# Edge groups of a graph layer: transposed one-hot rows made by a compare on broadcast destinations

### What does this kernel compute?

```python
h = (x_flat @ W_gat).reshape(M, HEADS, NUM_EXPERTS)          # 4 heads, 4 experts
a_src = (h * att_src).sum(-1);  a_dst = (h * att_dst).sum(-1)
e = leaky_relu(a_src[src] + a_dst[dst], negative_slope=0.2)
ee = exp(e - segment_max(e, dst)[dst])
alpha = ee / (segment_sum(ee, dst)[dst] + 1e-16)
agg = segment_sum(h[src] * alpha[:, :, None], dst) + b_gat   # scores for the top-2 experts
```

### What does the change do?

The destinations, transposed once, are written to DRAM as one long line of int16. For each group ScalarE's queue issues a DMA that reads 1152 of them and broadcasts them to all 128 partitions. VectorE compares them with its partition's node (tensor_scalar, is_equal), which gives the transposed one-hot rows (OT) directly, two groups ahead. The PE transposes and the ACT copies of each group are gone. The 27 score matmuls of group g + 1 run within group g, into one of two banks, and read their block from a table; the output, the weights and the moving operand now have addresses that depend on g. Og is still made, now for the same group, between the first and the second value part. The last pair of groups beyond the end is no longer gathered. In the setup, ACT copies the turned destinations to int16 and eight DMAs write them out.

```diff
 # setup
+            for u in range(TURN):                                       # ScalarE
+                act.wait_ge(turned_dst, u + 1)
+                act.activation(line[u], pR[:, 4 * (u % 2):4 * (u % 2) + 4, :].rearrange("p a b -> p (a b)"), ACT.Copy).then_inc(line_made, 1)
+            for u in range(TURN):                                       # SyncE
+                sp.wait_ge(line_made, u + 1)
+                sp.dma_start(dst_line[u * T * P:(u + 1) * T * P].rearrange("(k c p) -> c k p", k=4, c=P),
+                             line[u].rearrange("c (k p) -> c k p", k=4)).then_inc(line_out, 16)
...
 # ScalarE, each group
+            def load_row_dst(g):
+                col = act.value_load(pair_col[0:1, bass.ds(g >> 1, 1)], min_val=0, max_val=COLS + PAD - PT) + (g % 2) * GT
+                act.dma_start(row_dst[:, bass.ds(g % 2, 1), :], dst_line[bass.ds(col * P, GT * P)].unsqueeze(0).unsqueeze(0).broadcast_to([P, 1, GT * P])).then_inc(row_dst_in, 16)
...
                 def group(g):
-                    copy(AG, g, "T8", OTf[:, 8 * P:GT * P], OT8, (TG, "T8"))
-                    copy(AG, g, "next_T", OTf[:, 0:8 * P], OTp, (TG, "next_T"))
+                    act.wait_ge(row_dst_in, 16 * (g + 3))
+                    act.sem_inc(passed, 1)
+                    act.wait_ge(VG.sem, VG.at(g - 1, "OT_after_next"))
+                    act.sem_inc(passed, 1)
+                    load_row_dst(g + 3)
...
 # TensorE, each group
+            def dstscore(g):
+                block = pe.value_load(pair_blk[0:1, bass.ds(g >> 1, 1)], min_val=0, max_val=NB - 1)
+                for k in range(GT):
+                    for part in range(3):
+                        m = pe.matmul(d8[:, bass.ds(g % 2, 1), k * 8:(k + 1) * 8].rearrange("p o f -> p (o f)"),
+                                      OT[:, bass.ds(g % 2, 1), k * P:(k + 1) * P].rearrange("p o e -> p (o e)"),
+                                      dm3[:, bass.ds(block, 1), part, :].rearrange("p o f -> p (o f)"),
+                                      start=(part == 0), stop=(part == 2))
+                return m
...
                     pe.wait_ge(VG.sem, VG.at(g - 1, "weights"))
-                    pe.transpose(OT8, og(g)[:, 8, :], identb[:, :]).then_inc(TG.sem, 2 if first else 1)
+                    pe.wait_ge(VG.sem, VG.at(g - 1, "OT_after_next"))
+                    dstscore(g + 1).then_inc(TG.sem, 2 if first else 1)
                     if not first:
                         pe.wait_ge(VG.sem, VG.at(g - 1, "parts"))
                         sums_of(g - 1, q).then_inc(TG.sem, 1)
-                    pe.wait_ge(AG.sem, AG.at(g, "T8"))
-                    for k in range(GT):
-                        for part in range(3):
-                            m = pe.matmul(d8[:, k * 8:(k + 1) * 8], OT[:, k, :],
-                                          dm3[:, bass.ds(block, 1), part, :].rearrange("p o f -> p (o f)"),
-                                          start=(part == 0), stop=(part == 2))
-                    m.then_inc(TG.sem, 1)
-                    pe.wait_ge(VG.sem, VG.at(g - 1, "onehot_after_next"))
-                    transposed_rows(g + 1).then_inc(TG.sem, 1)
...
 # VectorE, each group
+            def onehot_columns(g):
+                return vec.tensor_scalar(OT[:, bass.ds(g % 2, 1), :].rearrange("p o e -> p (o e)"), row_dst[:, bass.ds(g % 2, 1), :].rearrange("p o e -> p (o e)"),
+                                         pair_base[:, bass.ds(g >> 1, 1)], None, op0=ALU.is_equal)
...
-                    vec.wait_ge(TG.sem, TG.at(g, "dstscore"))
+                    vec.wait_ge(TG.sem, TG.at(g - 1, "next_dstscore"))
...
-                    vec.tensor_tensor(value(0), rows[:, :, 1:6], weight[:, :].unsqueeze(2).broadcast_to([P, GT * H0, 1 + E0]), ALU.mult).then_inc(ring_freed, 1)
-                    vec.wait_ge(ring_freed, g + RING + 1)
+                    cg.count(vec.tensor_tensor(value(0), rows[:, :, 1:6], weight[:, :].unsqueeze(2).broadcast_to([P, GT * H0, 1 + E0]), ALU.mult))
+                    onehot_rows(g).then_inc(ring_freed, 1)
+                    cg.wait(vec)
                     do(cg, vec.tensor_tensor(value(1), value(0), high(0), ALU.subtract))
+                    vec.wait_ge(ring_freed, g + RING + 1)
                     vec.tensor_tensor(value(2), value(1), high(1), ALU.subtract).then_inc(VG.sem, 1)
-                    vec.wait_ge(ring_filled, g + 3)
-                    onehot_rows(g + 2).then_inc(VG.sem, 1)
+                    vec.wait_ge(row_dst_in, 16 * (g + 3))
+                    onehot_columns(g + 2).then_inc(VG.sem, 1)
```

More of the change, by code:

```diff
@@ L12 @@
 I32 = mybir.dt.int32
+I16 = mybir.dt.int16
 U32 = mybir.dt.uint32
@@ L31 @@
 NEG = 9e15
-OGS = 4
+OGS = 2
 FAR = 1e30
@@ L111, in program @@
     sorted_dst = nc.dram_tensor("sorted_dst", (P, COLS + PAD), F32, kind="Internal").ap()
+    dst_line = nc.dram_tensor("dst_line", ((COLS + PAD) * P,), I16, kind="Internal").ap()
     node_rows = nc.dram_tensor("node_rows", (M, PW), F32, kind="Internal").ap()
@@ L163, in program @@
             wl.append((w[name], a[name]))
-        spare = [sb("spare0", [P, COLS + NP]), sb("spare1", [P, COLS + PAD])]
+        spare = [sb("spare0", [P, COLS + NP + 56]), sb("spare1", [P, COLS + PAD])]
         filters = lambda k: spare[0][:, k * T:(k + 1) * T].rearrange("p (f m) -> p f m", f=FC)
@@ L175, in program @@
         iota = sb("iota", [P, P], BF16)
+        iota_rel = sb("iota_rel", [P, P], BF16)
+        line_pad = sb("line_pad", [P, PAD], I16)
         onesb = sb("onesb", [P, P], BF16)
@@ L187, in program @@
         adjc = sb("adjc", [P, Q, P], I32)
-        words = sb("words", [P, GT * P // 2])
+        words = sb("words", [P, GT * P])
         parts = sb("parts", [P, 2 * NB])
@@ L200, in program @@
         tabs = sb("tabs", [P, NP], I32)
-        pair_col, tile_expert = tabs[0:1, :], tabs[64:65, 0:NTAB]
+        pair_col, pair_blk, tile_expert = tabs[0:1, :], tabs[32:33, :], tabs[64:65, 0:NTAB]
         tile_base, region_end = tabs[96:97, 0:NTAB], tabs[96:97, NTAB:NTAB + E1]
@@ L220, in program @@
         yb = sb("yb", [P, Q, E0, P])
-        stage = spare[0][:, 3688:3688 + 2 * GT * PW].rearrange("p (h o k w) -> p h o k w", h=2, o=1, k=GT)
+        stage = spare[0][:, 3768:3768 + 2 * GT * PW].rearrange("p (h o k w) -> p h o k w", h=2, o=1, k=GT)
         gidx = sb("gidx", [P, 2, GT], U32)
         ring_dst = sb("ring_dst", [P, RING, GT])
-        OTf = words[:, :].bitcast(BF16)[:, 0:GT * P]
-        OT = OTf.rearrange("p (k e) -> p k e", k=GT)
+        OT = words[:, :].bitcast(BF16).rearrange("p (o e) -> p o e", o=2)
+        row_dst = spare[0][:, 2104:2104 + GT * P].bitcast(I16).rearrange("p (o e) -> p o e", o=2)
+        line = [t[:, k * T // 2:(k + 1) * T // 2].bitcast(I16) for t in (bufA, bufB, bufC, bufD) for k in range(2)]
         pairw = sb("pairw", [P, GT * H0, 2])
@@ L230, in program @@
         listed = [spare[0][:, 2104 + t * Q * (ROW + 2):2104 + (t + 1) * Q * (ROW + 2)].rearrange("p (q w) -> p q w", q=Q) for t in range(2)]
-        xr = spare[0][:, 3176:3176 + T]
-        mkb = spare[0][:, 4200:4200 + T // 2].bitcast(BF16)
+        xr = spare[0][:, 3256:3256 + T]
+        mkb = spare[0][:, 4280:4280 + T // 2].bitcast(BF16)
         negb = parts[:, :].bitcast(BF16)
@@ L304, in program @@
         pR = psG[:, :].rearrange("p (a b) -> p a b", b=P)
[L305 to L308, removed]
+        sums = p5[:, 0:Q * 3 * VW]
+        d8 = psG[:, :].rearrange("p (o c) -> p o c", o=2)[:, :, 0:GT * 8]
         pS0, pS1 = (pS[:, 4 * k:4 * k + 4, :].rearrange("p a b -> p (a b)") for k in range(2))
@@ L328, in program @@
         reduced_dst = sem("reduced_dst")
+        line_made = sem("line_made")
+        line_out = sem("line_out")
+        row_dst_in = sem("row_dst_in")
         pairs_ready = sem("pairs_ready")
@@ L386, in program @@
         AE = Steps(sem("scalar_e"), [f"{s}{e}" for e in range(E0) for s in ("gelu0_", "gelu1_", "y")], first=0)
-        VG = Steps(sem("vector_g"), ["weights", "parts", "onehot_after_next"])
-        TG = Steps(sem("tensor_g"), ["T8", "sums_of_last", "dstscore", "next_T"])
-        AG = Steps(sem("scalar_g"), ["T8", "next_T"])
+        VG = Steps(sem("vector_g"), ["weights", "parts", "OT_after_next"])
+        TG = Steps(sem("tensor_g"), ["next_dstscore", "sums_of_last"])
         qs = range(Q)
@@ L504, in _ @@
                 wait(gidx_in[h], 16 * turns + 16)
+            sp.wait_ge(VD.sem, VD.at(NCH - 1, "agg"))
+            wait(row_dst_in, 32 * turns + 48)
             for c in range(NCH):
@@ L751, in _ @@
             act.activation(dargs, dargs, ACT.Exp).then_inc(d_exp, 1)
-            act.wait_ge(TG.sem, TG.at(-1, "next_T"))
-            act.activation(OTf[:, 0:8 * P], OTp, ACT.Copy).then_inc(AG.sem, AG.n)
+            def load_row_dst(g):
+                col = act.value_load(pair_col[0:1, bass.ds(g >> 1, 1)], min_val=0, max_val=COLS + PAD - PT) + (g % 2) * GT
```

(89 more changed lines are left out.)

1 line of the change is left out of this document (added).

### What does the profiler show before the change?

One profiled execution on the slowest core, in us unless ns is written; L12 is line 12 of the kernel. 1 busy time (PEld: TensorE's weight loads), 2 busy tenths in 40 slices (PEclk: granted clock), 3 DMA queues, 4 the chain that ended last, 5 costly groups with the idle time before them and its releaser, 6 DMA issues.

```text
span 6080.3 us, 110284 instructions
## 1 busy us (share of the span) xinstructions
PE 4336.4 (71%) x28700; PEld 3095.7 (51%) x28701; DVE 3572.8 (59%) x10075; ACT 2464.3 (41%) x4956; POOL 2880.7 (47%) x2892
## 2 busy tenths in 40 slices
PE   2777687874267777777777777777777777729994
PEld 1555455553145555555555555555555555417773
DVE  8888888875346656655655665665665565512223
ACT  1545555552133433443443443443344343414441
POOL 0000000000777775666566566566566566765552
PEclk8888888877566767776776776776677677769997
DMA  3010000003222322222222222222222222234447
GB/s 104 35 35 28 34 28 34 28 33 69 35 37 34 43 34 29 38 31 29 38 32 29 38 31 29 35 34 29 29 38 32 29 37 55 81 97 142 140 139 219
DMA packets 462756, 315.31 MB, mean 52 GB/s; under 512 B 168766, under 2 KB 397422, under 8 KB 461950
## 3 DMA queue, kind: packets, MB, share of 16 engines
q0 software_dynamic: 91712, 67.57, 11.2%
q1 hardware_dynamic: 270126, 183.79, 10.6%
q10 hardware_dynamic: 100624, 60.96, 3.8%
HBM read 187.57 MB, written 95.43 MB: 47 GB/s over the span
## 4 chain that ended last, share of the span: by engine, by line
PE 38%; DVE 29%; issue 13%; ACT 9%; POOL 5%; DVEq 4%; DMA 2%; SPq 1%; ACTq 0%; POOLq 0%
PE pS L1087 4%; PE p L1289 4%; DVE spare L1330 4%; PE p L1099 4%; PE pS L931 3%; POOL xslot L615 3%; ACT big L785 2%; PE psG L1282 2%; PE pS L1282 2%; PE p L943 2%; PE p L1059 2%; DVE X L1732 2%; PE psG L1031 2%; POOL spare L606 2%; DVE nb_ L1361 1%
## 5 line engine op out<-in xcount | busy, mean ns | idle before, releaser
L606 POOL DMA_INDIRECT spare<-node_rows,gidx x2322 | 2329.2, 1003 | 1244.5 <-issue 669.8
L1330 DVE TENSOR_TENSOR spare<-spare 128x2048 f32<-128x2048 f32 (+1 forms) x442 | 749.0, 1744 | 34.4 <-ACT spare L650 27.4
L591 POOL PARTITION_ALL_REDUCE gmall<-gmx x1 | 2.3, 2312 | 1419.6 <-DVE gmx L1507 1419.6
L1059 PE MATMUL p<-dm,words 128*128 (+1 forms) x6912 | 242.7, 168 | 557.4 <-ACT words L642 553.8
L1059 PEld LDWEIGHTS p<-dm,words 128*128 128x128 bf16 x6912 | 215.2, 101 | 586.6 <-issue 350.9
L642 ACT ACTIVATE words<-psG 128x1024 bf16<-128x1024 bf16 x256 | 262.2, 1024 | 615.9 <-PE psG L1031 614.1
L1585 DVE SCALAR_TENSOR_TENSOR Og<-ring_dst,pair_base,iota 128x1152 bf16 (+1 forms) x258 | 366.1, 1419 | 143.4 <-SPq L501 104.5
L1641 DVE TENSOR_TENSOR pairw<-ring,p 128x72 f32<-128x72 f32 x256 | 59.8, 234 | 646.1 <-PE p L1059 379.9
L1099 PEld LDWEIGHTS p<-vext,spare 128*128 128x128 f32 x2048 | 398.2, 296 | 50.7 <-issue 43.7
L626 POOL DMA_INDIRECT yrows<-big,small x288 | 283.4, 984 | 271.2 <-DVE sm L1831 198.9
L1099 PE MATMUL p<-vext,spare 128*128 128x17 f32 x2048 | 401.1, 345 | 8.2 <-DVE bufC L1673 4.7
(11 more groups left out here) (411 smaller groups left out, 9446.0 us busy)
## 6 DMA issues: line engine op xcount, KB each, us to landing
spare<-in_m_W SPq DMA_DIRECT2D x148, 256.0 KB, 2.9
spare<-node_rows,gidx POOLq DMA_INDIRECT x2322
expert_rows<-yb SPq DMA_DIRECT2D x32, 1024.0 KB, 4.3
yb<-expert_rows ACTq DMA_DIRECT2D x32, 1024.0 KB
ring<-spare SPq DMA_DIRECT2D x258, 126.0 KB
ring<-xslot SPq DMA_DIRECT2D x74, 264.0 KB, 3.2
spare<-yrows SPq DMA_DIRECT2D x32, 512.0 KB, 8.8
spare<-xrows SPq DMA_DIRECT2D x32, 268.0 KB, 3.1
```

The lines of the kernel that those rows point to most:

```text
L606: pool.indirect_dma_start(out=stage[:, h, 0, k, :], out_offset=None, in_=node_rows, in_offset=bass.IndirectOffsetOnAxis(ap=gidx[:, h, k:k ...
L1059: m = pe.matmul(d8[:, k * 8:(k + 1) * 8], OT[:, k, :], dm3[:, bass.ds(block, 1), part, :].rearrange("p o f -> p (o f)"), start=(part == 0) ...
L1330: m = vec.tensor_tensor(y[o], x[0], x[1], op)
```

### How long did it take before?

| what | value |
|---|---|
| time, median of 3 runs (lowest, highest) | 6084.72 us (6067.23, 6085.08) |
| profiled execution, its span | 6082.06 us, 6080.3 us |
| busy over the span: PE, DVE, ACT, POOL | 71%, 59%, 41%, 47% |
| 3100 to 3600 us: PE, DVE, ACT, POOL busy | 377.03, 301.14, 203.28, 305.23 us |
| same stretch: granted TensorE clock, DMA share | 0.71, 0.24 |
| groups of 9 columns | 256 |
| DVE idle before L1641 (all of the span), of that for L1059 | 646.1 us, 379.9 us |

### Faster or slower?

New time over old: 0.9661, so faster.

The changed kernel takes 5874.38 us (median; 5867.47 to 5876.92), the kernel before 6082.78 us beside it: a ratio of 0.9661, with a 95% interval from 0.9642 to 0.9679. That is 208 us less.

The account below looks back on a forecast made before the run. No engine is full; the chain across engines sets the time. Busy time roughly cancels; released waits of 145 to 290 us, less VectorE, setup and waits that move on, gain about 110 us: 5975 us, range 5850 to 6110.

Parts of the forecast that it names:

- forecast gain: Whole kernel: released waits of 145 to 290 us, less 40 to 80 us for VectorE and 10 us setup, about 110 us.
- released waits: Group loop: a quarter to half of TensorE's 357.6 us idle before score matmuls returns, 145 to 290 us over 256 groups.
- removed work: Groups, 2400 to 4700 us: transposes, 67 us of the chain, go; ScalarE regains 162.8 us; busy time on the path roughly cancels.
- TensorE's idle row: Before transposes and score matmuls, 2400 to 4700 us: TensorE idle 357.6 us until ScalarE's copies come, 2.2 us a group.
- The second compare: VectorE, every group: 1152 elements added at 0.4 to 0.8 us, some 40% on the path, 25 to 50 us.
- TensorE level: Groups: score matmuls' address steps raise 0.96 us to 1.6 to 2.1 us, about 75 us on the path, offsetting removed transposes.
- the feared worst case: Score matmuls: each of the 27 pays its own address step, taking them to 4 us a group.
- The setup: Before the groups: the setup gets some 10 us longer.
- The other side: Score matmuls: 3 us more on half of 256 groups, half the gain, gives about 6200 us; slower had chance 0.22.

### Why was the prediction right in its direction, and where its terms were off?

The time was forecast at 5975 us, in a range of 5850 to 6110 us; 5874.4 us lies in it, near its lower end, and the forecast gain of 110 us is about half of the 208 us measured. The mechanism was right; that the time fell inside the range is in part luck, as two errors of the sum cancelled.

**The cause.** The prediction said that the gain would be released waits and not removed work. That held. With transposes and copies of the old size put back as work that nothing waits for, the kernel took 5841.6 us, no more than without. With TensorE's score matmuls made to wait for ScalarE to reach its group, and no work added, it took 6253.8 us, and with the scores made within the group again as well, 6224.2 us. The gain lies in the loop over the groups (from the first to the last aggregate), which went from 3540.7 to 3275.1 us. The main cause of the measured gain is that TensorE no longer waits for ScalarE's in-order program: with the scores within the group, it shortens the loop by 222.7 us (3628.2 to 3405.5 us), and in the kernel with that wait put back TensorE stood idle for ScalarE alone 226 us of the loop. The second is that the scores lie ready a group ahead, another 130.4 us (to 3275.1 us), of which a share can be the mean granted clock (0.69 against 0.73). Being ahead pays only in this order: with TensorE still waiting for ScalarE it makes the loop 20 us longer. Against these stand 87.5 us by which the loop is longer than before with both undone, net of the work removed; what makes them up stays open.

**The size of the released waits.** They were put at 145 to 290 us, as a quarter to a half of TensorE's idle time before the score matmuls, cut again for waits that move on. This is the term that was mis-sized: the two releases together are 353.1 us (222.7 + 130.4). TensorE's idle row, from which the term was taken, does not hold all that a release gives back: in one group of the kernel before (at 3408 us), TensorE stood 8.6 us for a copy of 0.3 us and VectorE behind it another 4.0 us. How the rest comes about no run shows.

**The tail, missing from the sum.** In the changed kernel the buffers for the last layer's lists of rows share their place with the broadcast destinations, so SyncE waits for the last aggregate and the last broadcast before it loads them (two lines of the change that the printed diff leaves out). The prediction had no term for it. The part behind the loop grew by 77 us, with TensorE's wait for the last layer's first tile up from 95 to 176 us. With the list buffers moved out of the shared place and that wait gone, the kernel took 5775.0 us, 99 us less and below the range. This error and the one before it pull in opposite directions, which is why the sum came out in its range.

**Costs on VectorE.** The second compare, of 1152 elements, was put at 0.4 to 0.8 us; it measured 0.520 us, against 1.418 us for the compare with a broadcast tensor. The prediction took some 40% of it to lie on the path; no run shows that share. The Trainium skill, "VectorE: DVE Perf Modes", section "Mode 4×_2P — both tricks at once", says that an operation with a single packed 16-bit source can move four elements a cycle. With the 0.96 GHz and the fixed term of about 150 cycles that the same page gives in its section "The TRN2 errata — SBUF-src ops pay a fixed extra latency per instruction", an estimate by it is (1152 / 4 + 150) / 0.96 = 456 ns, and 756 ns at two elements a cycle. The trace's 520 ns is near the first and well below the second, so it agrees in the mode and not to the nanosecond.

**TensorE level.** The score matmuls were put at 1.6 to 2.1 us a group because of address steps (TensorE's sequencer works out an operand's address from registers). They took 1.48 us in the mean, a little below that: 1.74 to 1.80 us where nothing was queued ahead of them, and 0.82 us where other matmuls were. Twelve steps a group were measured (3075 in 256 groups), not 27: the feared worst case did not come. That the nine sums of a group change was not in the prediction: they went from 244.3 to 375.8 us, as they now stand right behind the score matmuls; with the score matmuls moved behind them again they took 283.7 us. All transposes, score matmuls and sums together went from 801 to 755 us of busy time, so "level" held roughly. The prediction's count of removed work left out the ninth transpose of each group (59.4 us on TensorE and 76.2 us of copies on ScalarE over the kernel); as put-back work cost no time, nothing hangs on it. Another cost had no term: the score matmuls now load their block's number into a register first. In 141 of 256 groups this load began only when TensorE was already idle, and some 0.94 us passed from its start to the first score matmul. What that costs the kernel no run shows.

**The setup** was said to get 10 us longer. It did not: the path from the reduce of the maxima to the last split of the score terms took 70.1 us before and 70.4 us after. The first aggregate came 20.5 us earlier. 6 us of that stood already at the start of this path (1430.5 against 1436.7 us); the rest goes along with VectorE no longer waiting for the second gathered group before the first scores.

**The other side.** The way to a slower kernel was seen in one address step for each of the 27 score matmuls, at about 6200 us. That sum does not come out of its own terms: 3 us on 128 groups are 384 us, and with half of the forecast gain (55 us net, at most 145 us gross) off, the time is about 6320 us or more. The real way lay elsewhere: with TensorE left waiting for ScalarE's place, the same compare and the same broadcast give 6224 to 6281 us, slower than the 6082 to 6086 us of the kernel before. The gain hangs on the order of the waits; the new way of making the rows pays because it takes ScalarE out of that order.

### What carries over to other kernels?

When an engine with a long in-order program gives another a small copy, price the handshake by where that engine stands in its program and not by the copy: 0.3 us of copying held TensorE for 8.6 us in one group here, and taking the engine out of the chain was worth more than running ahead; running ahead paid only after that. When a buffer moves into a shared place, look for the wait that guards it and ask whether the end of the kernel stands behind it. And put work back without its waits before crediting a gain to work that was removed.

### What did the runs show of the hardware that was not expected?

In these traces TensorE's address steps lengthen the work only where too little is queued ahead of them. The same nine sums took 0.42 us where other work kept the array busy ahead of them and 1.45 to 1.48 us when the array was idle or had just run matmuls with register addresses of their own; over the kernel, nine transposes a group ahead of the sums took them from 375.8 to 265.1 us. That added work cost no time: the kernel with it was 33 us faster.

Where TensorE waits before the score matmuls, it now waits for the most part for VectorE: the compare two groups ahead is what released it, in the view of that line (waiting engine, us, times):

```profile
  PE psG L1063: 250.1, 44
```

Behind that release the sequencer still has to load the block's number (ns min/median/max), and the address steps follow, so that at least 1.27 us passed from the end of such a compare to the first score matmul:

```profile
L1060 PEldq TENSOR_LOAD <-tabs x257: 297/304/569, 1503.5 to 4885.3; - x129
```

This load does not depend on the compare, but the program has it behind the wait; whether the kernel gains with the load ahead of the wait was not run. TensorE's idle time before the score matmuls fell from 557.4 to 402.7 us only, 155 us, while the loop became 266 us shorter. VectorE, too, stands in its turn between pieces of other chunks; what share of the gain each of the shorter waits gave, the traces don't split.
